# Attention and routed experts on one core: two weight sets, the experts' second product inside a step, new start and end

### What does this kernel compute?

```python
x = x + 0.5 * ffn(layernorm(x))          # stage 0
x = x + attention(layernorm(x))          # stage 1: 16 heads of width 8, bias by distance
x = x + 0.5 * ffn(layernorm(x))          # stage 2

def ffn(x):
    x = x + msa(layernorm(x, ln1))       # attention without bias
    xf = layernorm(x, ln2)
    one_hot = one_hot(argmax(xf @ gate_w + gate_b), 8)
    h = gelu(einsum('td,edh->teh', xf, w1))    # 8 experts, 128 -> 512
    y = einsum('teh,ehd->ted', h, w2)          # 512 -> 128
    return x + einsum('te,ted->td', one_hot, y)
```

### What was edited?

- **The second product.** `pe_down` and ACT's copy `m_out` no longer stand behind their step but between its halves, behind two of the four scores.
- **Two sets of weights.** `w1` and `w2` have two sets each. A group's first two trips load theirs 13 to 10 steps ahead of its first trip, later trips two trips ahead. The first tokens are loaded four steps ahead instead of two. `store_tokens` stands ahead of the load of `w2`. To make room, the scratch for POOL's DMA descriptors is set to 4096 bytes.
- **Paced pieces.** While pieces of the bias are due, SP waits in each step until TensorE has made that step's first score.
- **The end.** The last batch's two outputs stand at steps 764 and 771 instead of 771 and 779, and its routing stands at step 781 instead of 789. For the last half batch POOL begins `z` ahead of the projection, DVE adds and normalizes. The last batch is stored in two halves.
- **The beginning.** DVE clears the tiles ahead of its first wait, POOL clears one. The second half batch is split in the tile `probs`, so that it waits neither for the first one's split nor for its store.

```diff
...
-SEMAPHORES = 96
+SEMAPHORES = 104
+LAST = [(STAGES - 1, B - 1, h) for h in range(2)]
...
 def output_step(n, b, h):
+    if (n, b, h) in LAST:
+        return STEPS - 4 + 7 * h
     return 8 * (WINDOWS * (n * B + b + 1) + h) + 3
 def route_step(n, b):
+    if (n, b, 1) in LAST:
+        return output_step(n, b, 1) + 10
...
 def gather_step(n, b):
+    if (n, b, 1) in LAST:
+        return trip_step(n, b, TRIPS - 1) + 8
...
+DOWN_STEPS = {trip_step(n, b, trip) + 2: [(n, b, trip)] for n, b in SETS for trip in range(TRIPS)}
...
+        if project_index[n, b, h] != 1:
+            return all_parts, qk
+        return probs[:, 0:3, :].bitcast(BF16).rearrange("p s (t c) -> p s t c", t=2), probs[:, 4:6, :]
...
-    w1 = [k.sb(f"m_w1_{r}", [P, HID]) for r in range(SLOTS)]
-    w2 = [k.sb(f"m_w2_{r}", [P, 4, C]) for r in range(SLOTS)]
+    w1 = [[k.sb(f"m_w1_{p}_{r}", [P, HID]) for r in range(SLOTS)] for p in range(2)]
+    w2 = [[k.sb(f"m_w2_{p}_{r}", [P, 4, C]) for r in range(SLOTS)] for p in range(2)]
...
     def load_w1(sp, n, b, trip):
+        done = trip_index(n, b, trip)
+        sp.wait_ge(routed, set_index[n, b] + 1)
+        if done >= 2:
+            sp.wait_ge(taken, seat[("m_hidden", *trip_key(done - 2), SLOTS - 1)] + 1)
...
     def store_batch(sp, b):
+        if (2, b, 1) in LAST:
+            for h in range(2):
+                sp.wait_ge(last_gathered[h], 4 * 16)
+                sp.dma_start(tokens[:, h * 4:h * 4 + 4, :], k.x[:, group_tiles(b, h), :]).then_inc(finished, 16)
+            return
...
     def sp_between(sp, step):
+        cutting = any(-1 - CUT_LOADS <= step - s < 15 for s in NEAR_STEPS)
+        if cutting or step // 8 * len(QUIET) < QUADS * (CUTS + STRIP_CUTS):
+            sp.wait_ge(scored, seat["exp", step // UNIT_STEPS, step % UNIT_STEPS * 4] + 1)
...
-            if step == first - 2:
+            for trip in range(2):
+                if step == route_step(n, b) + 13 + 2 * trip:
+                    load_w1(sp, n, b, trip)
+                if step == route_step(n, b) + 14 + 2 * trip:
+                    load_w2(sp, n, b, trip)
+            if step == first - 4:
                 load_tokens(sp, n, b, 0)
-                load_w1(sp, n, b, 0)
-                load_w2(sp, n, b, 0)
             for trip in range(TRIPS):
-                if step == trip_step(n, b, trip) + 2 and trip + 1 < TRIPS:
-                    load_tokens(sp, n, b, trip + 1)
-                    load_w1(sp, n, b, trip + 1)
+                if step == trip_step(n, b, trip) + 2:
+                    if trip + 1 < TRIPS:
+                        load_tokens(sp, n, b, trip + 1)
+                    if trip + 2 < TRIPS:
+                        load_w1(sp, n, b, trip + 2)
                 if step == trip_step(n, b, trip) + 3:
-                    if trip + 1 < TRIPS:
-                        load_w2(sp, n, b, trip + 1)
                     store_tokens(sp, n, b, trip)
+                    if trip + 2 < TRIPS:
+                        load_w2(sp, n, b, trip + 2)
...
+    def pool_begin_last(pool, n, b, h):
+        first = group_tiles(b, h).start
+        pool.wait_ge(o_normed, ffn_index[n, b, h])
+        for t in range(4):
+            last = pool.tensor_scalar(z[:, t, :], k.x[:, first + t, :], mv[:, first + t, 0:1],
+                                      rstd[:, first + t:first + t + 1], op0=ALU.subtract, op1=ALU.mult)
+        last.then_inc(last_begun, 1)
+
+    def pool_end_last(pool, n, b, h):
+        x = k.x[:, group_tiles(b, h), :]
+        pool.wait_ge(o_stats, ffn_index[n, b, h] + 1)
+        link(pool, pool.tensor_scalar(moved_var[:, :], z_mv[:, :, 1], EPS, None, op0=ALU.add))
+        pool.tensor_tensor(z_rstd[:, :], moved_var[:, :], k.minus_half[:, :], op=ALU.pow).then_inc(last_scaled, 1)
+        link(pool, pool.tensor_scalar(attended[:, :, :], z[:, :, :], 0.5, None, op0=ALU.mult))
+        link(pool, pool.tensor_tensor(x, x, attended[:, :, :], op=ALU.add))
...
             pe_values(pe, u * UNIT_STEPS + t, i)
+            if i == 0:
+                pe_middle(pe, u * UNIT_STEPS + t)
...
+    def pe_middle(pe, step):
+        for n, b, trip in DOWN_STEPS.get(step, ()):
+            pe_down(pe, n, b, trip)
...
-                if since == 2:
-                    pe_down(pe, n, b, trip)
...
+        if s == 0 and project_index[n, b, h] > 1:
             act.wait_ge(p_split, project_index[n, b, h])
...
     def dve_first_split(dve, n, b, h):
-        dve.wait_ge(p_stored, at * STORE_DMAS * 16)
...
+    def dve_add_last(dve, n, b, h):
+        dve.wait_ge(last_begun, 1)
+        dve.wait_ge(taken, seat["o_project", n, b, h] + 1)
+        dve.tensor_tensor(z[:, :, :], z[:, :, :], attended[:, :, :], op=ALU.add).then_inc(o_added, 1)
+
+    def dve_norm_last(dve, n, b, h):
+        before = set_index[n, b] - 1
+        dve.wait_ge(last_scaled, 1)
+        dve.wait_ge(scattered[before % 2], (before // 2 + 1) * KT * 16)
+        dve.wait_ge(taken, seat[("o_norm", *SETS[before], h)] + 1)
+        for t in range(4):
+            last = dve.tensor_scalar(zn[:, h * 4 + t, :], z[:, t, :], z_mv[:, t, 0:1], z_rstd[:, t:t + 1],
+                                     op0=ALU.subtract, op1=ALU.mult)
+        last.then_inc(o_normed, 1)
...
+            pool.memset(k.kst[2][:, :, :], -1.0).then_inc(ones_in, 1)
...
         def _(dve):
+            dve_link(dve, dve.memset(row_max[:, :], 0.0))
+            dve.memset(heads_bank[:, :], 0.0).then_inc(bank_ready, 1)
+            for p in range(2):
+                dve_link(dve, dve.memset(k.kst[p][:, :, :], -1.0))
             dve.wait_ge(first_in, 5 * 16)
...
-            for p in range(STAGED):
-                dve_link(dve, dve.memset(k.kst[p][:, :, :], -1.0))
-            dve_link(dve, dve.memset(row_max[:, :], 0.0))
-            dve_link(dve, dve.memset(heads_bank[:, :], 0.0))
...
-    nc = bacc.Bacc("TRN2", target_bir_lowering=False, num_devices=1)
+    nc = bacc.Bacc("TRN2", target_bir_lowering=False, num_devices=1, dynamic_dma_scratch_size=4096)
```

119 lines of the change are left out of this document (70 added, 49 removed).

### What does the profiler show before the change?

The page is one execution under the profiler, slowest core; times in us unless marked ns, Lnnn a source line. Parts: engine busy times, 40 slices in busy tenths (PEclk is TensorE's granted clock), DMA queues, the critical chain, the costliest instruction groups (busy, mean ns, idle before and its releaser), DMA issues.

```text
span 2692.2 us, 63549 instructions
## 1 busy us (share of the span) xinstructions
PE 2393.4 (89%) x24940; PEld 947.9 (35%) x24940; DVE 1966.4 (73%) x3256; ACT 2023.6 (75%) x3724; POOL 807.2 (30%) x1087
## 2 busy tenths in 40 slices
PE   3899987888998999999999999999998998998824
PEld 1232323323533543443333333332223432533524
DVE  6988993687588579668888888898987697597000
ACT  1688875777788778777777777888988887888711
POOL 1353432443243151224333113114121033043051
PEclk7899998989999999999999999999999999999957
DMA  4333245534324542643533423211103304303324
GB/s 110 98 109 111 64 118 157 141 86 114 104 61 99 168 141 89 174 129 96 150 104 97 141 81 104 61 26 38 50 17 86 105 14 104 104 14 75 99 54 132
DMA packets 259826, 257.55 MB, mean 96 GB/s; under 512 B 48860, under 2 KB 216604, under 8 KB 255400
## 3 DMA queue, kind: packets, MB, share of 16 engines
q1 hardware_dynamic: 248264, 245.10, 31.5%
q0 software_dynamic: 11264, 8.40, 1.8%
HBM read 189.54 MB, written 76.15 MB: 99 GB/s over the span
## 4 chain that ended last, share of the span: by engine, by line
PE 54%; DVE 16%; ACT 7%; issue 7%; DMA 6%; SPq 6%; POOL 3%; POOLq 0%; DVEq 0%; ACTq 0%
PE psum L905 18%; DVE maxes L1209 12%; PE psum L832 10%; PE psum L867 8%; PE psum L888 4%; ACT probs L1092 4%; PE psum L1040 4%; DMA neg_max<-max_parts 3%; PE psum L1029 3%; PE psum L848 2%; SPq L468 2%; PE psum L956 2%; ACT L1092 2%; DMA q_staged<-neg_max 1%; DVE biased L1214 1%
## 5 line engine op out<-in xcount | busy, mean ns | idle before, releaser
L1092 ACT ACTIVATE probs<-psum 128x512 f32<-128x512 f32 x3072 | 1659.5, 598 | 320.3 <-PE psum L867 182.3
L1209 DVE TENSOR_REDUCE maxes<-psum 128x2 f32<-128x1024 f32 x1216 | 1435.4, 1218 | 394.6 <-PE psum L832 392.2
L905 PE MATMUL psum<-probs,v_ones 128*9 128x256 f32 (+1 forms) x11520 | 947.5, 401 | 0.0
L867 PE MATMUL psum<-q_staged,k_staged 51*128 51x512 bf16 (+1 forms) x3072 | 638.9, 384 | 62.5 <-ACT probs L1092 41.0
L832 PE MATMUL psum<-k_staged,q_staged 48*128 48x512 bf16 x3072 | 612.8, 395 | 78.9 <-DVE maxes L1209 50.0
L1214 DVE CUSTOM_DVE_ANT_0 biased<-psum,strips 128x512 bf16<-128x512 f32 x640 | 413.0, 687 | 113.7 <-PE psum L832 101.4
L644 POOL CAST max_parts<-max_turned 128x32 bf16<-128x32 f32 x96 | 20.1, 209 | 1318.9 <-DVE max_turned L1252 1318.9
L832 PEld LDWEIGHTS psum<-k_staged,q_staged 48*128 48x128 bf16 x3072 | 147.8, 93 | 725.2 <-DVE maxes L1209 364.2
L867 PEld LDWEIGHTS psum<-q_staged,k_staged 51*128 51x128 bf16 (+1 forms) x3072 | 258.5, 95 | 216.3 <-ACT probs L1092 96.6
L905 PEld LDWEIGHTS psum<-probs,v_ones 128*9 128x9 f32 x11520 | 171.1, 88 | 395.5 <-issue 282.5
L1029 PE MATMUL psum<-m_yt,m_w 128*128 128x128 f32 x960 | 133.7, 303 | 22.7 <-DMA m_w<-in_w 22.3
(11 more groups left out here) (143 smaller groups left out, 1571.7 us busy)
## 6 DMA issues: line engine op xcount, KB each, us to landing
m_w<-in_w SPq DMA_DIRECT2D x240, 256.0 KB, 3.4
near<-bias_near SPq DMA_DIRECT2D x16, 1920.0 KB, 9.7
q_staged<-q_parts SPq DMA_DIRECT2D x96, 192.0 KB
k_staged<-k_parts SPq DMA_DIRECT2D x96, 192.0 KB
strips<-bias_strips SPq DMA_DIRECT2D x16, 1152.0 KB, 5.6
q_parts<-p_part SPq DMA_DIRECT2D x24, 384.0 KB, 3.2
k_parts<-p_part SPq DMA_DIRECT2D x24, 384.0 KB, 3.8
bias_cuts<-bias_window SPq DMA_DIRECT2D x64, 120.0 KB
```

The costliest lines, as they stand in the source:

```text
L867: mm_ = pe.matmul(bank[:, :], k.kst[p][rows_, j // 2, kt * P:(kt + 1) * P], k.qst[p][rows_, j // 2, half * HALF:(half + 1) * HALF], start= ...
L905: last = pe.matmul(heads_bank[32 * j:32 * j + VC, columns], k.v[:, batch_of(u) * KT + kt, u % QUADS * 4 + j, :], probs[:, step % 3 * 4 + j ...
L1092: act.activation(probs[:, step % 3 * 4 + e % 4, :], bank[:, :], ACT.Exp).then_inc(taken, 1)
L1209: dve.reduce_max(maxes[u % 2][:, half, 2 * i:2 * i + 2, t, chunk], slot, AX.X).then_inc(drained, 1)
```

### What were the times without the change?

| | |
|---|---|
| three runs | 2679.43, 2681.46 (median), 2685.08 us |
| the profiled execution: time, span | 2694.05, 2692.2 us |
| busy: PE, ACT, DVE, POOL | 89%, 75%, 73%, 30% of the span |
| mean granted TensorE clock | 0.945 of full speed |
| chain that ended last: PE, DVE, ACT | 54%, 16%, 7% |
| the same chain: issue, DMA, SPq, POOL | 7%, 6%, 6%, 3% |
| DMA | 257.55 MB, 96 GB/s on average |
| last 142 us (from 2550 on) | POOL, DMA and trips one after another |

### Faster or slower?

The kernel now needs 3.6% less time.

The changed kernel takes 2586.02 us (median of 4 runs, 2583.05 to 2590.35), the kernel before 2681.31 us beside it: 0.9644 of its time, 95% interval 0.9625 to 0.9664. Run again in another session beside the last experiments it took 2579.97 us (5 runs, 2579.19 to 2581.98), 0.9619 with 0.9605 to 0.9633. So the change gains 95 to 103 us. The forecast was 2561 us with a range from 2530 to 2605: direction and range were right, the number 19 to 25 us too low. The measured time also lies above 2545 to 2578, which the forecast gave as its own range, and nearer to the sums of rival (a), 2588, and rival (b), 2590.

What follows compares the result with a forecast made beforehand. The prediction took TensorE as the bound, with DVE's reductions just behind. Its terms, 29 + 33 - 4 + 8 + 3 + 11 + 23 + 17 = 120 us, gave 2574 for the profiled execution, 2561 for the median, range 2530 to 2605.

Steps and rivals of the forecast that it cites:

- rival (a): SP's queue, full in stage 0, keeps the gains of the loads; 2588 us, chance 0.13.
- rival (b): In the trips the stall only moves to ACT and the 29 us stay; 2590 us, chance 0.08.
- The second product: In 29 trips TensorE's wait of a score on an exponential goes: 29 us gained.
- Tokens and weights ahead: At groups' first trips TensorE's waits for tokens and weights go: 33 us gained, less 4 for late maxima.
- Group (0, 0): The first wait there stays about as long; its further trips, with SP relieved, gain 8 us.
- Pacing: SP's wait for a score before each step's pieces keeps bursts out of the maxima's way: 3 us gained.
- The beginning: Earlier clears and separate tiles for the second split bring the first unit's loads about 11 us earlier.
- The end, outputs: From the last heads to the gates, work moved ahead or to DVE gains 23 us.
- The end, trips: SP's issues, 7.9 us per trip, bound the last five trips: 41 us instead of 60, 17 taken as gain.
- (c): Stage 0 clears up: group (0, 0) loses 25 us of waits, maxima never late; 2535 us, chance 0.10.
- (d): The smaller descriptor scratch makes POOL wait for indirect DMAs to land: 163 us lost, 2724 us, chance 0.03.
- (e): DVE takes what TensorE gives back; only the two ends' 51 us remain; 2630 us, chance 0.04.

Runs made afterwards that it cites:

- down_behind: The changed kernel with the second product, and ACT's reading of it, put back behind the step: 2621.42 us.
- end_tokens: The changed kernel with, in the last group, the tokens of the trip after next issued between the store and the second weight block: 2577.37 us.
- down_alone: The kernel before with only the second product moved between the halves of its step, one set of weights: 2652.67 us, ratio 0.9890.

### Why was the forecast right, and where it was off?

Against its own profiled execution the forecast had 120 us of gain, by place: 11 at the beginning, 15 in units 6 to 10 (8 for group (0, 0), about 4 of the 29 for its products, 3 for the pacing), 54 in the other groups, 40 at the end. The profile of after shows 11.8, nothing (0.1 lost), 64.0 and 30.5; 0.6 were lost in units 0 to 5. Its second profile shows 12.4, 3.6, 67.1 and 31.1, with 2.1 lost.

The better measure is the kernel before with the small scratch: as fast as before by its median, and profiled nearer to it, at a span of 2683.0 us. By the same starts of exponentials:

```
gain in us          forecast   from before      from before, small scratch
                               after, again     after, again
beginning               11     11.8  12.4       11.0  11.6
units 0 to 5             0     -0.6  -2.1        0.1  -1.4
units 6 to 10           15     -0.1   3.6        1.3   5.0
other groups            54     64.0  67.1       53.2  56.3
the end                 40     30.5  31.1       30.8  31.4
sum                    120    105.6 112.1       96.4 102.9
```

The last two columns add up to what the medians show, 95 and 103. So the forecast's excess lies in two places, units 6 to 10 and the end. Term by term:

*The second product, 29 us.* Right in mechanism and nearly in size: 30.7 alone, 35 to 41 undone, 28.2 in the wait that was named. ACT's new wait is there as forecast, 38.2 us over 40 products. The trips of group (2, 0) are 16.97, 14.95, 15.95 and 14.95 us apart where 15.3 to 16 was written, 15.7 on average.

*Tokens and weights ahead, 33 less 4.* Right in mechanism, somewhat too high. With the product undone, the stretch from unit 11 to the last step takes 1857.5 us; that is 34.1 less than the profile of before (1891.6), but 23.3 less than the one with the small scratch (1880.8), for the forecast's 29. The product alone gives 32.0 in the same stretch (1848.8), for the forecast's 25. That the two together came out at 53 to 56 for 54 is in part luck. No first trip from group (0, 2) on waits 3 us for tokens any more. The medians are lower still: `down_behind` is 61.9 us faster than the kernel before beside it, of which some 45 lie at the beginning and the end in its trace, and 17 are left for the loads in all groups and the pacing, where the forecast had 40. The split between tokens and weights was never priced, and could not be added up. The price for late maxima was about right: from 620 us to the last step TensorE's waits on the staged queries went from 8.0 us to 14.0 in the second profile.

*Group (0, 0), 8 us.* Wrong: 0 to 5, together with its products and the pacing. The step that failed is the one that took the relief of SP's queue as time of TensorE. The forecast saw that four blocks now stand where two stood, and that the first wait would stay; it then gave the later trips 8 us. The runs showed that TensorE's waits for tokens and maxima there stay between 27.6 and 30.8 us in the changed kernel and in three other orders of the queue, and were 25.8 before. Around the first trip the queue is full; why the later trips gained nothing stays open.

*Pacing, 3 us.* Too small to be told: the two medians agree, from sessions that can differ by 6 us.

*The beginning, 11 us.* Right, 12. The first reduction's scores start at 41.50 instead of 53.28:

```profile
41.50 1.04 PE L903 MATMUL psum<-k_staged,q_staged 48*128 48x512 bf16 x4 [9.93 <-DMA k_staged<-k_parts]
```

*The end, outputs, 23 us.* Right: 39.12 less 15.93 is 23.2.

*The end, trips, 17 us.* Together with group (0, 0) the worst step. From the gates to the end of the span it took 103.2 us and takes 96.0: 7.3 gained. Three sizes were off. The first tokens are used 3.5 us later after the gates (24.62 instead of 21.15), not 2. The trips start 9.9 us apart, not 8, so the four intervals gave 8.3 and not 16. And the last trip, which I gave about 3, gave 1.6 (12.65 instead of 14.25 us from its start to the first gather). The 7.9 us per trip was a sum over SP's issues as if they ran back to back; but in the queue a weight block waits for the product before it, and the tokens, which could go at once, stand behind it. TensorE then waits, its granted clock is 0.50 behind the wait, and the next trip's 24 first products take 5.46 us instead of 2.92:

```profile
2536.00:2541.00 5.00, 5.00 (x24) 5.00 (x25) 0.00 (x0) 1.20 (x2) 0.00 (x0) 0.50 0.87 256
```

Both edits to this queue brought the trips closer, to 33.9 us in all by another order and to 31.5 with tokens and stores taken out of it, which shows what stands ahead of the tokens as the cause; SP's bare issue time, the forecast's bound, let intervals down to 6.78 pass while a lead lasted.

*The step from the profile to the median.* The terms fell 14.4 us short against the profiled execution (2574 forecast, 2588.45 measured), but 25 against the median. The profiled execution of before was 12.6 us above its median, and the forecast took that off after the sum, as if the excess were in both kernels. The profile of after is only 2.4 above its own. The profiles of before and of before with the small scratch show the same waits of TensorE (tokens 60.9 and 60.8 us, exponentials 41.0 and 40.0, weights 22.3 and 21.9). What differs is above all the clock in units 11 to 16 (before, then small scratch, then the changed kernel):

```profile
648.40:998.40 350.00, 331.21 (x3183) 151.39 (x3179) 244.41 (x413) 283.38 (x508) 122.58 (x156) 0.96 0.40 114
649.70:992.70 343.00, 325.08 (x3183) 145.39 (x3180) 244.24 (x413) 283.22 (x508) 122.98 (x156) 0.98 0.41 117
637.30:963.50 326.20, 319.59 (x3183) 143.18 (x3179) 243.63 (x413) 283.52 (x509) 122.76 (x156) 0.99 0.40 114
```

TensorE is busy 331.2, 325.1 and 319.6 us (the number behind the length of the stretch) for the same 3183 instructions, at a granted clock of 0.96, 0.98 and 0.99. So in the profiled execution of before the excess stood where the change leaves almost none, and a comparison with it shows 64 us in the other groups. That flattered the sum against the profile by some 10 us; it is not a term that went wrong.

Of the rivals, (a) was true in group (0, 0), where its price of 13 us fits the 10 to 14 that were missing, and not in the other groups. Its 2588 was nevertheless nearer than 2561, because the end's 9 us were missing too, which it did not name. (b) is refuted by the product's two runs, (c) by the 25.4 us for which group (0, 0) still waits, (d) by the scratch, (e) by the 53 to 56 us of the other groups. The sum of (c), 2535, does not follow from its own terms: 25 us in place of 8, and no 4 for late maxima, make 2540.

### What carries over to other kernels?

Put a long product of TensorE over the table load and the work of the engine that would otherwise stall it, and price it by the waits that go: that held within a few us. Before crediting a gain to a relieved queue, ask whether the queue has any gap in that stretch; if not, an order only chooses who is late, and the gain needs a second queue, as at the end here. And compare places with a profiled execution near the median, or the excess of a slow one passes for a gain of the change, here 10 us. A profile's name for a wait needs a second look too: "issue" stood for a DMA that had just landed.

### What did the runs show of the hardware?

Two sessions of the same program differed by 6 us in their medians, with ranges of 3 and 7 us that did not overlap, which is more than the 0.2% I had taken as what can be told. Whether they ran on one chip is not on record.

Switching ACT from Gelu to Exp cost 1.32 us from the end of one (2037.99) to the start of the other (2039.31), 1.28 of it the table load. The Trainium skill ("ScalarE: Activation LUTs", section "What ACT_TABLE_LOAD costs") has the same 1283 ns for the load, but with a drain 2.66 us for each switch; here the measurement decides, and the drain is not to be seen.

TensorE's clock fell behind short idle stretches at the end. While TensorE had nothing to do, from 2494 to 2515 us, it was granted 0.50 (1.2 of 2.4 GHz), the first trip after it ran its 24 products in 5.04 us by the chain's rows and the second in 2.92. Waits of only 3.17 and 3.82 us between trips had the same effect: 5.46 us each time, so that each of these waits cost another 2.5 us. In `end_tokens` a wait of 3.89 us was followed by 24 products in 4.54 us, and in `down_alone` four waits of 3.13 to 4.28 us between the trips by 4.41 to 5.46, so the price varies between 1.5 and 2.5 us.

```profile
2494.00:2515.00 21.00, 0.00 (x0) 0.00 (x0) 2.64 (x13) 0.00 (x0) 13.76 (x12) 0.50 0.70 193
```

An issue of one piece of the bias on SP takes 0.6 us, and in the full stretch ahead of group (0, 0) up to 2.5; three DMAs of weights whose address is read from memory take 3.5 us with their register loads.
